# Latent attention by pairs of heads: a masked-minimum instruction, split result products and interleaved weight products

## The edit

Heads are taken in pairs. One PSUM bank holds the projected queries of two heads (512 columns); ACT copies it whole, DVE multiplies the swapped halves by the sine, and POOL multiplies by the cosine and adds. One DVE instruction adds the mask and takes the row's minimum (the keys carry the negated scale), in place of one that adds and one that takes the maximum. The normalisation is divided the other way: POOL takes the first 128 columns, and DVE the other 256 as a product of two tensors. The value products of a pair stand together, 64 output rows each. The result product is made in three fp32r passes from split operands, in place of one fp32 matmul. The lower part of the query latent is padded with zeros to 128 rows. The value-out weight products stand between the other weight products, the down-projection and the keys, and the split of the down weights and part of the rope weights is made by POOL during the norm ahead. `copy_result` and `branch_stats` are as they were; `load_rope` and `split_rope` carry the rope weights through a small staging tile in six parts. Core of the diff:

```diff
+    def load_rope(sp, i):
+
+        if i >= 2:
+            sp.wait_ge(S["rope_lo"], i - 1)
+        else:
+            sp.wait_ge(S["wd_split"], 2)
+        heads, stage = rope_heads(i), rope_stage(i)
+        if i < 3:
+            sp.dma_start(stage, d["w_q_up_rope_low6"][:, heads]).then_inc(S[f"rope{i % 2}"], 16)
+        else:
+            sp.dma_start(stage[0:QL - P], d["w_q_up_rope_high6"][:, heads]).then_inc(S[f"rope{i % 2}"], 16)
+            sp.dma_start(stage[QL - P:P], d["w_q_up_rope_high6"][:, heads]).then_inc(S[f"rope{i % 2}"], 16)
+
+    def split_rope(pool, i):
+        pool.wait_ge(S[f"rope{i % 2}"], LANDED[i])
+        if i > 3:
+            pool.wait_ge(S["rope_lo"], i)
+        heads, stage = rope_heads(i), rope_stage(i)
+        out = (wq1_hi if i < 3 else wq2)[:, heads, L:2 * L]
+        low, rows = (wq1_lo, slice(0, P)) if i < 3 else (wq2, slice(QL - P, P))
+        nc.gpsimd.tensor_copy(out, stage).then_inc(S["rope_hi"], 1)
+        pool.wait_ge(S["rope_hi"], i + 1)
+        nc.gpsimd.tensor_tensor(low[rows, heads, L:2 * L], stage[rows], out[rows].bitcast(FP32),
+                                ALU.subtract).then_inc(S["rope_lo"], 1)
 
...
+        for i in range(4):
+            load_rope(sp, i)
+
+    def gpsimd(pool):
+        whole = wd[:]
+        pool.wait_ge(S["wd"], 16)
+        nc.gpsimd.tensor_copy(wd_hi[:], whole).then_inc(S["wd_split"], 1)
+        pool.wait_ge(S["wd_split"], 1)
+        nc.gpsimd.tensor_tensor(wd_lo[:], whole, wd_hi[:].bitcast(FP32), ALU.subtract).then_inc(S["wd_split"], 1)
+        split_rope(pool, 0)
+        split_rope(pool, 1)
...
+    UNITS = BATCHES * H
+    ALL_PAIRS = BATCHES * PAIRS
+    KR = 2
+    QRING, SRING, PRING = 3, 5, 4
+    ROPE_PARTS = 6
...
+            sp.dma_start(uv, d["w_uv6"]).then_inc(S["uv"], 16)
+            for j in range(PAIRS):
+                if j >= 2:
+                    sp.wait_ge(S["vo_mm"], j - 1)
+                sp.dma_start(wout[:, j % 2], d["w_out6"][:, 2 * j:2 * j + 2]).then_inc(S[f"out{j % 2}"], 16)
+                if j == 1:
+                    load_rope(sp, 4)
+                    load_rope(sp, 5)
+                    sp.dma_start(cos[L:P, :], d["cos6"]).then_inc(S["tab"], 16)
+                    sp.dma_start(sin[L:P, :], d["sin6"]).then_inc(S["tab"], 16)
+            sp.wait_ge(S["q_mm"], KR)
+            sp.dma_start(mask[:], d["causal6"]).then_inc(S["mask"], 16)
...
+        @block.tensor
+        def _(pe):
...
+            def value_product(j):
+                if j == 0:
+                    pe.wait_ge(S["uv"], 16)
+                pe.wait_ge(S[f"out{j % 2}"], 16 * (j // 2 + 1))
+                if j >= 2:
+                    pe.wait_ge(S["vo_lo"], j - 1)
+                for e in range(2):
+                    ins = nc.tensor.matmul(bank[4 + j % 2][L * e:L * (e + 1), :], uv[:, 2 * j + e, :],
+                                           wout[:, j % 2, e, :], start=True, stop=True)
+                ins.then_inc(S["vo_mm"], 1)
...
+            def project(p, e):
+
+                r = KR + p
+                bt, pair = divmod(p, PAIRS)
+                h, tok, b = 2 * pair + e, slice(bt * SEQ, (bt + 1) * SEQ), bank[r % 2][:, e * SEQ:(e + 1) * SEQ]
+                if e == 0:
+                    pe.wait_ge(S["rot"], r - 1)
+                    if p == 0:
+                        pe.wait_ge(S["c_lo"], 2 * NH2)
+                        pe.wait_ge(S["zero"], 1)
+                        pe.wait_ge(S["rope_lo"], ROPE_PARTS)
+                        pe.wait_ge(S["b_lo"], H // 8)
+                split_matmul(nc, b, (wq1_hi[:, h, :], wq1_lo[:, h, :]), (cq1_hi[:, tok], cq1_lo[:, tok]),
+                             True, False)
+
+                nc.tensor.matmul(b, wq2[:, h, :], cq2_hi[:, tok], start=False, stop=False)
+                ins = nc.tensor.matmul(b, wq2[:, h, :], cq2_lo[:, tok], start=False, stop=True)
+                if e == 1:
                     ins.then_inc(S["q_mm"], 1)
...
+            def scores(u):
+                bt, p = u // H, u // 2
+                pe.wait_ge(S["q_add"], KR + p + 1)
+                if u >= 2:
+                    pe.wait_ge(S["maxed"], u - 1)
+                q, k = q_t[:, p % QRING, u % 2, :], k_t[:, bt * SEQ:(bt + 1) * SEQ]
+                nc.tensor.matmul(bank[2 + u % 2][:, 0:P], q[:, 0:P], k[:, 0:P], start=True, stop=True)
+                nc.tensor.matmul(bank[2 + u % 2][:, P:W], q[:, P:SEQ], k, start=True, stop=True).then_inc(
+                    S["s_mm"], 1)
+
...
+            def values(p):
+
+                bt = p // PAIRS
+                pe.wait_ge(S["p_copied"], 2 * p + 2)
+                if p >= 1:
+                    pe.wait_ge(S["o_lo"], p)
+                for e in range(2):
+                    nc.tensor.matmul(bank[5][L * e:L * (e + 1), 0:SEQ], ckv[:, 2 * bt, :],
+                                     pt[:, (2 * p + e) % PRING, 0:SEQ], start=True, stop=False)
+                for e in range(2):
+                    ins = nc.tensor.matmul(bank[5][L * e:L * (e + 1), P:SEQ], ckv[:, 2 * bt + 1, :],
+                                           pt[:, (2 * p + e) % PRING, SEQ:W], start=False, stop=True)
+                ins.then_inc(S["pv"], 1)
...
+            def result(p, t):
+
+                if t == 0:
+                    pe.wait_ge(S["o_lo"], p + 1)
+                bt, pair = divmod(p, PAIRS)
+                if pair == 0 and bt:
+                    pe.wait_ge(S["y"], 2 * (bt - 1) + t + 1)
+                tok = slice(t * P, (t + 1) * P)
+                split_matmul(nc, bank[6 + t][:], (o_hi[:, p % 2, tok], o_lo[:, p % 2, tok]),
+                             (wvo_hi[:, pair, :], wvo_lo[:, pair, :]), pair == 0, pair == PAIRS - 1).then_inc(
+                    S["y_mm"], 1)
...
+            pe.wait_ge(S["wd_split"], 2)
+            down(0)
+            down(1)
+            latent_products(0)
+            latent_products_rest(0)
+            for i in range(1, H // 8):
+                value_product(2 * i - 2)
+                latent_products(i)
+                value_product(2 * i - 1)
+                latent_products_rest(i)
+            value_product(6)
+            down(2)
+            value_product(7)
+            value_product(8)
+            down(3)
+            value_product(9)
+            keys(0)
+            value_product(10)
+            value_product(11)
+            keys(1)
+            for j in range(12, PAIRS):
+                value_product(j)
+            for p in range(2):
+                for e in range(2):
+                    project(p, e)
...
+            for u in range(UNITS + 10):
+                if u < UNITS:
+                    scores(u)
+                    if u // 2 + 2 < ALL_PAIRS:
+                        project(u // 2 + 2, u % 2)
+                p = (u - 8) // 2
+                if 0 <= p < ALL_PAIRS:
+                    result(p, u % 2)
+                if 0 <= u - 3 < UNITS:
+                    transposes(u - 3)
+                p = (u - 5) // 2
+                if u % 2 and 0 <= p < ALL_PAIRS:
+                    values(p)
...
+            def copy_projection(r):
+
+                act.wait_ge(S["q_mm"], max(r + 1, KR))
+                if r - KR >= QRING:
+                    act.wait_ge(S["s_mm"], 2 * (r - KR - QRING) + 2)
+                nc.scalar.activation(rope_target(r), two(bank[r % 2][:]), ACT.Copy).then_inc(S["q_copied"], 1)
+
+            def exp(u):
+                act.wait_ge(S["maxed"], u + 1)
+                for i, (lo, hi) in enumerate(((0, P), (P, W))):
+                    ins = nc.scalar.activation(sc[:, u % SRING, lo:hi], sc[:, u % SRING, lo:hi], ACT.Exp,
+                                               bias=nmin[:, u % SRING, i:i + 1], scale=-1.0,
+                                               accum_out=den[:, u % SRING, i:i + 1])
+                ins.then_inc(S["exped"], 1)
...
+            def value_high(j):
+                act.wait_ge(S["vo_mm"], j + 1)
+                if j == PAIRS - 3:
+                    act.wait_ge(S["rope_lo"], ROPE_PARTS)
+                nc.scalar.activation(wvo_hi[:, j, :], bank[4 + j % 2][:], ACT.Copy).then_inc(S["vo_hi"], 1)
...
+            def out_high(p):
+                act.wait_ge(S["pv"], p + 1)
+                if p >= 2:
+                    act.wait_ge(S["y_mm"], 2 * (p - 1))
+                nc.scalar.activation(o_hi[:, p % 2, :], bank[5][:, 0:SEQ], ACT.Copy).then_inc(S["o_hi"], 1)
...
+            for u in range(UNITS + 8):
+                if 0 <= u - 3 < UNITS:
+                    copy_probs(u - 3)
+                if u < UNITS:
+                    exp(u)
+                if u % 2 == 0:
+                    if u // 2 + 1 < ALL_PAIRS:
+                        copy_projection(KR + u // 2 + 1)
+                    if 0 <= (u - 6) // 2 < ALL_PAIRS:
+                        out_high((u - 6) // 2)
...
+            def rotate(r, scaled=0):
+
+                out = rope_target(r)[L:P]
+                if scaled:
```

(120 more changed lines are left out.)

563 lines of the change are left out of this document (200 added, 363 removed).

## The program it belongs to

```python
c_q = hidden_states @ w_q_down                      # 192 wide
q_nope = (c_q @ w_q_up_nope)                        # 32 heads x 128
q_rope = rope(c_q @ w_q_up_rope)                    # 32 heads x 64
c_kv = hidden_states @ w_kv_down                    # 64 wide, shared by all heads
k_rope = rope(hidden_states @ w_k_rope)             # 64 wide, shared by all heads
q_lat = einsum('bhsd,hdr->bhsr', q_nope, w_uk)      # 32 heads x 64
scores = (einsum('bhsr,btr->bhst', q_lat, c_kv) + einsum('bhsd,btd->bhst', q_rope, k_rope)) / sqrt(192)
probs = softmax(where(causal, scores, lowest))
out_lat = einsum('bhst,btr->bhsr', probs, c_kv)
out = concat_heads(einsum('bhsr,hdr->bhsd', out_lat, w_uv)) @ w_out
```

## Baseline

| what | value |
|---|---|
| time, median of 3 runs | 2961.03 us (2959.61 to 2961.29) |
| span of the profiled execution | 2961.0 us |
| PE busy in the span | 2409.1 us (81%) |
| DVE, ACT, POOL busy in the span | 1892.9, 1044.5, 1022.9 us |
| first and last start of the loop's third transposes (128 units) | 2067.0 and 2540.9 us |
| granted clock of PE, 2060 to 2500 us | 0.98 to 1.00 |
| slices 24 to 27 of 40 (from 0): PE busy in tenths, granted clock in tenths | 7 6 7 6, 8 7 6 8 |
| the two exponentials of a unit, mean ns of one | 393 (128 columns) and 495 (256 columns) |
| reciprocal, mean ns | 166 |

### Profiler output for the unedited kernel

One profiled execution on the slowest core, in us unless ns is written; L12 is line 12 of the kernel. 1 busy time (PEld: TensorE's weight loads), 2 busy tenths in 40 slices (PEclk: granted clock), 3 DMA queues, 4 the chain that ended last, 5 costly groups with the idle time before them and its releaser, 6 DMA issues. The chain is left out here.

```text
span 2961.0 us, 37345 instructions
## 1 busy us (share of the span) xinstructions
PE 2409.1 (81%) x13136; PEld 1679.3 (57%) x13136; DVE 1892.9 (64%) x3690; ACT 1044.5 (35%) x2713; POOL 1022.9 (35%) x734
## 2 busy tenths in 40 slices
PE   5888988898968947778713687676999999799998
PEld 5777777687756722222202465354666666477776
DVE  2656656655663279999997655444888888632223
ACT  2444444344434263333320301331555555511112
POOL 3423332422103115555543100102444444255553
PEclk8999999998988956766656788768999999899999
DMA  2100010100003000000000100032000000122221
GB/s 75 37 33 18 22 36 15 36 22 29 1 16 132 1 13 1 0 0 0 0 6 6 52 3 2 20 142 87 1 1 1 1 1 1 46 87 91 89 86 61
DMA packets 20269, 94.28 MB, mean 32 GB/s; under 512 B 3202, under 2 KB 4226, under 8 KB 15666
## 3 DMA queue, kind: packets, MB, share of 16 engines
q1 hardware_dynamic: 20084, 91.90, 9.1%
HBM read 89.79 MB, written 2.10 MB: 31 GB/s over the span
## 5 line engine op out<-in xcount | busy, mean ns | idle before, releaser
L1139 DVE TENSOR_TENSOR_SCAN ssm_state<-ssm_decay,ssm_drive 128x512 f32<-128x512 f32 x128 | 287.7, 2248 | 0.0
L1069 POOL TENSOR_TENSOR ssm_read_out<-ssm_state,ssm_b_and_c 128x512 f32<-128x512 f32 x128 | 208.1, 1626 | 201.6 <-DVE ssm_state L1139 201.6
L1008 PE MATMUL bank<-ssm_read_out,ident 128*128 128x512 f32 x256 | 204.7, 918 | 74.5 <-POOL ssm_read_out L1069 74.4
L589 ACT ACTIVATE gqa_scores<-gqa_scores,gqa_neg_max 128x128 f32<-128x128 f32 (+1 forms) x256 | 114.6, 448 | 395.9 <-DVE gqa_neg_max L687 395.9
L1008 PEld LDWEIGHTS bank<-ssm_read_out,ident 128*128 128x128 f32 x256 | 59.3, 270 | 218.7 <-POOL ssm_read_out L1069 186.9
L2070 POOL TENSOR_TENSOR mla_queries_t<-mla_queries_t,mla_rotated 64x256 f32<-64x256 f32 x128 | 92.9, 726 | 247.2 <-DVE mla_rotated L2114 247.2
L697 DVE TENSOR_SCALAR gqa_scores<-gqa_scores,gqa_denominators 128x128 f32<-128x128 f32 (+1 forms) x256 | 174.9, 726 | 4.6
L2230 POOL TENSOR_TENSOR moe_w_lo<-moe_weights,moe_w_hi 128x1536 fp32r<-128x1536 f32 x40 | 139.8, 3496 | 107.1 <-DVE moe_w_hi L2364 107.1
L1050 ACT ACTIVATE ssm_decay<-ssm_dt,ssm_a 128x512 f32<-128x512 f32 x128 | 92.2, 722 | 230.1 <-DVE ssm_state L1139 230.1
L706 DVE TENSOR_TENSOR gqa_out_t_lo<-bank,gqa_out_t_hi 128x256 fp32r<-128x256 f32 x128 | 54.2, 423 | 172.8 <-ACT gqa_out_t_hi L605 172.3
L259 PE MATMUL bank<-ident,norm_normed 128*128 128x128 f32 x256 | 55.5, 393 | 120.3 <-ACT norm_normed L234 119.8
(11 more groups left out here) (382 smaller groups left out, 7202.0 us busy)
## 6 DMA issues: line engine op xcount, KB each, us to landing
moe_weights<-in_w SPq DMA_DIRECT2D x40, 768.0 KB, 4.3
gqa_weights<-in_Wqkv SPq DMA_DIRECT2D x8, 1536.0 KB, 6.6
gqa_weights<-in_Wo SPq DMA_DIRECT2D x8, 1024.0 KB, 4.7
mla_w_out<-in_w_out SPq DMA_DIRECT2D x8, 1024.0 KB, 6.4
mix_w_qkv<-in_Wqkv SPq DMA_DIRECT2D x3, 1024.0 KB, 4.8
mla_w_q_up_t<-in_w_q_up_nope_t SPq DMA_DIRECT2D x2, 1536.0 KB, 9.0
ffn_down_int<-in_down SPq DMA_DIRECT2D x11, 256.0 KB, 2.7
ffn_gate_int<-in_gate SPq DMA_DIRECT2D x4, 688.0 KB, 5.8
```

What stands on the lines that cost most here:

```text
L589: ins = nc.scalar.activation(sc[:, u % 3, lo:hi], sc[:, u % 3, lo:hi], ACT.Exp, bias=nmax[:, u % 3, i:i + 1], accum_out=den[:, u % 3, i:i ...
L1008: nc.tensor.matmul(bank[c][:], ident[:], hc[:, u % RING, :], start=(n == 0), stop=(n == STATES - 1)).then_inc(S["y_mm"], 1)
L1069: nc.gpsimd.tensor_tensor(hc[:, u % RING, :], hs[:, u % RING, :], bc[:, (u // KC) % RING, 1, :], ALU.mult).then_inc(S["read"], 1)
L1139: nc.vector.tensor_tensor_scan(hs[:, v % RING, :], da[:, v % RING, :], dbx[:, v % RING, :], 0.0, ALU.mult, ALU.add).then_inc(S["scan"], 1)
```

## Timing with the edit

The kernel now needs 6.9% more time.

The changed kernel takes 3166.69 us (median of 4 runs, 3164.45 to 3167.34) against 2961.16 us before. The ratio is 1.0692, with a 95% interval of 1.0677 to 1.0707: slower by some 205 us.

A forecast was written before the change was run, and what follows sets the result against it. A dependency ring of about 9.5 us a pair was to bound the loop: 134 us more there and 24 us less ahead made 3071 us. With a lower clock it said 3085 us, 8 times in 10 between 3000 and 3150.

The forecast's parts named there:

- a dependency ring replaces a full PE: In the loop: a chain of waits through ACT, DVE and POOL closes over each pair, 134 us more over 64 pairs.
- The ring at 9.5 us a pair: Loop, scores to the next pair's scores: chain of waits of about 9.5 us a pair, 608 us against 474 before.
- PE's 2.55 us to the last transpose: Start of the pair's chain: PE's scores, projection, result half and transposes take 2.55 us.
- the exponentials 1.27 against 1.3: ACT's part ahead of its query copy: copying the probabilities and taking exponentials, 1.3 us together.
- the two swaps 1.43 against 1.38: DVE's part behind ACT's query copy: two swaps at 0.69 us, the time of a 512-column copy, 1.38 us.
- the rotations 1.42 and 1.31 against 1.27 each: POOL's last part ahead of the next scores: two instructions at about 2.1 ns a column, 1.27 us each.
- POOL's normalisation was too small: POOL's instruction behind DVE's reciprocal: 0.46 us, priced at about 2.1 ns a column.
- Ahead of the loop 24 us less: Before the loop: waits for output weights (14.8 us) and the split of the down weights (9.0 us) go, 24 us less.
- the price of the clock: In the loop: PE idles a third of it, and a lower clock lengthens the chain a little, 3071 to 3085 us.
- the sum of the prediction: Whole kernel: 134 us more in the loop and 24 us less ahead of it make 3071 us.
- the half microsecond put down for handing over: In the pair's chain: half a microsecond for handing over, included in the about 9.5 us a pair.
- The rival, PE as the bound at 6.2 us a pair and 2860 us in all: Loop: the chain has more slack, PE bounds at 6.2 us, about 2860 us; faster by over 0.2% had chance 0.13.

## Afterwards

### Why the prediction was right in its cause and wrong in its size

**Slower, because a dependency ring replaces a full PE: right, and this is the main cause.** The prediction read from the diff that each pair's queries would be copied by ACT only behind the exponentials of the current unit, and that swap, reciprocal, POOL's normalisation and two rotations would follow in a row before the next pair's scores. The timeline of the changed kernel shows just this row, 11.32 us in one pair and 11.16 in the mean of the loop, where PE before took 7.46 at full use. With the copy of the queries moved to the front of ACT's iteration, and nothing else, the ring fell to 6.95 us and the kernel took 2895.7 us in place of 3166.7, and in place of 2961 before the change. Of these 271 us, 98 came with the clock (below) and 173 with the order alone: with filler matmuls that held the clock up, and the old order, the kernel took 3068.6 us. So it is the order of instructions that made the kernel slower, and not more work in the new ones. Cutting the ring elsewhere, with POOL's rotation ahead of its normalisation, gave only 54 us (3112.2 us), because another chain, through DVE's normalising product and PE's value products, was little shorter.

**The ring at 9.5 us a pair: nearly right.** With the clock held up by filler matmuls the mean pair took (2648.5 - 2036.9) / 63.5 = 9.63 us, and 9.80 in the middle of the loop. Of the terms, PE's 2.55 us to the last transpose measured 2.57 at the full clock, the exponentials 1.27 against 1.3, the two swaps 1.43 against 1.38, the rotations 1.42 and 1.31 against 1.27 each, handing over included. POOL's normalisation was too small, 0.91 against 0.46: its instruction took 0.60 us where DVE's normalising product did not run, and 0.83 us beside it. The prediction priced it from POOL's instructions on two tensors; the kernel before had this very form, with 926 ns for 256 columns.

**Ahead of the loop 24 us less: right in size, partly by luck.** It measured 26.8 us. But the two waits that the prediction counted out whole, for the output weights and for the split of the down weights, fell from 14.8 to 5.2 and from 9.0 to 2.0 us, which is 16.6. The products of w_q_up with w_uk, which it did not count, kept PE busy for 12.4 us in place of 22.6; the granted clock around them was 1.00 (1978 to 1997 us), and 0.50 before (1966 to 1990 us). No run takes the two apart.

**The step that failed: the price of the clock.** The prediction said that PE would idle a third of the loop, that a lower clock would lengthen the ring "a little", and put 14 us on it. It measured 98 us: the changed kernel took 3166.7 us, and 3068.6 us with filler matmuls that only kept PE busy. PE idled a third of the loop, as predicted (busy for 80.84 of 120 us): it stood still for some 2.2 us ahead of the value products and 1.8 us behind them in a pair. In 51 of 58 pairs it then ran half or more of the scores, projection, result half and transposes of the first unit at half speed, 1.2 GHz, and was back at 2.4 GHz before the second unit ended. This part of the ring took 4.18 us in the mean, between 2.57 and 4.68, in place of 2.58 with filler. That is 1.6 us a pair in the middle of the loop, and 97 us over the whole of it (708.6 against 611.6 us). By the prediction's own terms, an estimate: 2.55 us of PE's work in the ring, at half speed in all 64 pairs, would have cost up to 163 us, so 14 us was no safe allowance.

Without the clock, the sum of the prediction was 3071 us, 2 us from what the kernel took with filler. That closeness is partly luck: the 0.45 us a pair by which the normalisation was too small was covered by the half microsecond put down for handing over, and in that run the loop came out 4 us longer than forecast (138 us over the kernel before, against 134), the stretch ahead of it 6 us shorter (30 us gained, against 24).

The Trainium skill, TensorE: Matmul & The Clock Gate, section "HAM oscillation — how this bites in real kernels", describes a loop whose waits bring the clock down again in every turn; this trace agrees for 51 of 58 pairs, with 0.80 as the mean granted clock, though the waits here are for another engine and not for a transfer.

**The rival, PE as the bound at 6.2 us a pair and 2860 us in all, did not come true**, and its size was not reached even with the copy of the queries moved ahead (2895.7 us): that ring of 6.95 us still stood above PE's own work. With filler, at the full clock, PE's first iteration of a pair takes 2.38 us and the value products 0.81, from start to start; with the second iteration taken like the first, PE's work is an estimated 5.6 us a pair. So the change did shorten PE's part, from 7.46 us, but the loop could not use it. The prediction's own terms (7.4 less twice 0.25 and 0.26 us) give 6.4 and not 6.2.

### What to carry to other kernels

When a change batches work (here by pairs), follow one item around all in-order engine queues back to itself, and add up its instructions with what stands ahead of each in its queue; if that ring is longer than the busiest engine's work, the ring is the time. Start the next item's long chain at the front of each queue, not behind the current item's work. Where a matrix engine's part lies in a ring that leaves it idle, price that part at the lower clock too: here that was 98 of the 205 us lost.

### What the runs showed of the hardware

- The granted clock changed within a pair of 11 us, in 51 of 58 pairs: in one of them passes of 128x128 transposes started 0.21 us apart in the first unit of a pair (2502.20, 2502.41, 2502.62 us) and 0.11 us apart in the second (2505.40, 2505.51, 2505.61 us). Adding 12 matmuls to a pair, in PE's idle stretches, kept the granted clock at 1.00 and made the kernel 98 us faster.
- A DVE product of two SBUF operands, 128x256 (the probabilities times a broadcast column), took 0.42 us where none of POOL's instructions on two tensors overlapped it, and longer the more one did: about 0.47 us at 0.3 us of overlap (copy of the queries moved ahead), 0.99 us at 0.84 us (changed kernel) and 1.43 us at 1.15 us (POOL's rotation put first). Beside POOL's normalisation, which takes one tensor and a column, it kept its 0.42 us, and POOL's instruction took 0.83 us in place of 0.60. Beside DVE's masked minimum and low halves, which read PSUM and one SBUF operand, POOL's instruction kept its 0.60 us (POOL's rotation put first, 2492.27 us). The Trainium skill, SBUF — State Buffer, section "Who interferes with whom", says that a DVE instruction with two SBUF inputs contends with a GpSimd instruction that reads SBUF. The traces agree, by these durations; which of the two is held up differs with POOL's instruction.
- The value products of a pair, 64 output rows each on different rows of the bank, ran side by side: the 256-column pairs of passes of both heads took 2508.07 - 2507.61 = 0.46 us from start to the next group's start, where before one head's took 2305.65 - 2305.17 = 0.48 us.
- The masked minimum took 286 ns on 128 columns and 420 ns on 256, with 83 ns for each of its two accumulator reads; the old masking of 384 columns took 557 ns and the two maxima 286 and 409 ns. From the first of these instructions to the start of the next DVE instruction that was 2519.25 - 2518.70 = 0.55 us in one unit, and 2305.25 - 2304.02 = 1.23 us before.
